# Second attention layer: the first products with tokens on partitions

## What was changed

`ok` is made with tokens on partitions. The masked scores become the weights and `etok` moves (64 columns in place of 128); in the second product the queries become the weights and `state_k` moves. Each head has a bank of its own (4 and 5). The result is no longer transposed. In its place `cinv` is transposed, right behind the state products and ahead of `nxt[2]`, and ScalarE copies it out of bank 5 (`cinv_tok`); TensorE waits for that copy before the first products. VectorE multiplies both banks by `cinv_tok` into `okn`, and the maximum and the subtraction read `okn`.

```diff
@@ ScalarE, act_pair
                 if nxt:
                     nxt[0]()
+                act.wait_ge(cinv_turned, it + 1)
+                act.wait_ge(okn_ready, primed(it))
+                nc.scalar.copy(cinv_tok, ps[:, 5, :]).then_inc(cinv_tok_ready, 1)
                 if before:
                     act_keep_o(it - 1, p - 1)
@@ VectorE, dve_pair
                 dve.wait_ge(ok_done, it + 1)
-                dve.wait_ge(cinv_ready, primed(it + 1))
-                nc.vector.tensor_tensor(okn, ps[:, 4, :], cinv, ALU.mult).then_inc(okn_ready, 1)
+                dve.wait_ge(cinv_tok_ready, it + 1)
+                nc.vector.tensor_tensor(okn.rearrange("p (c h m) -> p h c m", c=NCH, h=2),
+                                        ps[:, 4:6, 0:256].rearrange("p h (c m) -> p h c m", c=NCH),
+                                        cinv_tok.rearrange("p (c h m) -> p h c m", c=NCH, h=2), ALU.mult).then_inc(okn_ready, 1)
                 if nxt:
                     nxt[2]()
 
-                dve.wait_ge(ok_turned, it + 1)
-                nc.vector.reduce_max(top, ps[:, 5, :].rearrange("p (g m) -> p g m", m=64), axis=AX.X).then_inc(top_ready, 1)
+                dve.wait_ge(okn_ready, primed(it + 1))
+                nc.vector.reduce_max(top, okn.rearrange("p (g m) -> p g m", m=64), axis=AX.X).then_inc(top_ready, 1)
                 dve.wait_ge(top_ready, it + 1)
                 nc.vector.tensor_tensor(shifted.rearrange("p (g m) -> p g m", m=64),
-                                        ps[:, 5, :].rearrange("p (g m) -> p g m", m=64),
+                                        okn.rearrange("p (g m) -> p g m", m=64),
                                         top.unsqueeze(2).to_broadcast([128, 8, 64]), ALU.subtract).then_inc(shifted_ready, 1)
@@ TensorE, pe_pair
                 last.then_inc(dv_done, 1)
+                pe.wait_ge(cinv_ready, primed(it + 1))
+                for c in range(NCH):
+                    last = nc.tensor.transpose(ps[:, 5, c * 128:(c + 1) * 128], cinv[:, c * TOK:(c + 1) * TOK], ident[:, :])
+                last.then_inc(cinv_turned, 1)
                 if nxt:
                     nxt[2]()
                 if before:
                     turn_o(it - 1)
 
-                for c in range(NCH):
-                    if c == NCH - 1:
-                        pe.wait_ge(statek_ready, it * 3 + 3)
+                pe.wait_ge(cinv_tok_ready, it + 1)
+                for c in range(NCH):
                     for h in range(2):
                         m = slice(h * 64, (h + 1) * 64)
-                        w = slice(c * TOK, (c + 1) * TOK)
-                        nc.tensor.matmul(ps[m, 4, w], etok[:, c, m], am[:, h, c, :], start=(c == 0), stop=False)
+                        nc.tensor.matmul(ps[:, 4 + h, c * 64:(c + 1) * 64], am[:, h, c, :], etok[:, c, m],
+                                         start=(c == 0), stop=False)
+                pe.wait_ge(statek_ready, it * 3 + 3)
                 for c in range(1, NCH):
                     for h in range(2):
                         m = slice(h * 64, (h + 1) * 64)
-                        w = slice(c * TOK, (c + 1) * TOK)
-                        last = nc.tensor.matmul(ps[m, 4, w], state_k[m, c - 1, :], q_[j][m, w],
-                                                start=False, stop=(c == NCH - 1))
+                        last = nc.tensor.matmul(ps[:, 4 + h, c * 64:(c + 1) * 64], q_[j][m, c * TOK:(c + 1) * TOK],
+                                                state_k[m, c - 1, :], start=False, stop=(c == NCH - 1))
                 last.then_inc(ok_done, 1)
                 if nxt:
                     nxt[3]()
-                pe.wait_ge(okn_ready, it + 1)
-                for c in range(NCH):
-                    w = slice(c * TOK, (c + 1) * TOK)
-                    last = nc.tensor.transpose(ps[:, 5, w], okn[:, w], ident[:, :])
-                last.then_inc(ok_turned, 1)
                 if nxt:
                     nxt[4]()
                     nxt[5]()
```

More of the change, by code:

```diff
@@ L149, in build_program @@
         pc = view(T)
+        cinv_tok = view(T)
         state_k = view(3 * 64, "p (c m) -> p c m", c=3)
@@ L195, in build_program @@
             a_done a_masked k_turned e_turned ktok_ready etok_ready csum_ready cinv_ready
-            dv_done statek_ready statev_ready ok_done okn_ready ok_turned top_ready shifted_ready
+            dv_done cinv_turned cinv_tok_ready statek_ready statev_ready ok_done okn_ready top_ready shifted_ready
             pv_ready total_ready pv_turned pc_ready b_done b_masked o_done ssq1_ready total2_ready var1_ready
@@ L212, in build_program @@
          s_done, vg_done, q_ready, k_ready, s_clipped, e_ready, vg_read, gate_ready, a_done, a_masked,
-         k_turned, e_turned, ktok_ready, etok_ready, csum_ready, cinv_ready, dv_done, statek_ready,
-         statev_ready, ok_done, okn_ready, ok_turned, top_ready, shifted_ready, pv_ready, total_ready,
+         k_turned, e_turned, ktok_ready, etok_ready, csum_ready, cinv_ready, dv_done, cinv_turned, cinv_tok_ready, statek_ready,
+         statev_ready, ok_done, okn_ready, top_ready, shifted_ready, pv_ready, total_ready,
          pv_turned, pc_ready, b_done, b_masked, o_done, ssq1_ready, total2_ready, var1_ready, gain_ready,
@@ L227, in build_program @@
                   cinv_ready, pc_ready, total2_ready, var1_ready, k4t_copied, q4t_copied, enc_copied,
-                  enc_done, xt_b16_ready, res_ready, gate_up_rounded, b_masked, ot_ready, og_ready)
+                  enc_done, xt_b16_ready, res_ready, gate_up_rounded, okn_ready, b_masked, ot_ready, og_ready)
         def primed(count):
```

## The computation

```python
z = cumlogsumexp(s, axis=2); g = exp(z_prev - z); p = exp(s - z)
hk = hk * g_t[:, :, None, :] + k_t[..., None] * p_t[:, :, None, :]   # per token
okT = einsum('bhk,bhkm->bhm', q_t, hk)
pvT = softmax(okT, axis=-1)
hv = hv * g_t[..., None] + p_t[..., None] * v_t[:, :, None, :]
ovT = einsum('bhm,bhmv->bhv', pv_t, hv)
```

## Baseline

| what | value |
|---|---|
| median of 3 runs | 1320.59 us (1318.12 to 1321.45) |
| profiled execution | 1319.18 us |
| its span | 1317.4 us |
| TensorE matmul busy | 1133.9 us (86%) |
| VectorE busy | 877.5 us (67%) |
| ScalarE busy | 545.2 us (41%) |
| GpSimd busy | 97.4 us (7%) |

### One profiled run, no edit

How to read it: one execution, slowest core, us unless ns; L and a number is a source line. 1 busy time by engine, 2 the same in 40 slices (tenths; PEclk the granted TensorE clock), 3 DMA queues, 4 the chain that set the end, 5 groups by cost and what they waited for, 6 DMA issues and landing times.

```text
span 1317.4 us, 23621 instructions
## 1 busy us (share of the span) xinstructions
PE 1133.9 (86%) x8770; PEld 706.4 (54%) x8776; DVE 877.5 (67%) x1641; ACT 545.2 (41%) x1325; POOL 97.4 (7%) x79
## 2 busy tenths in 40 slices
PE   5678886765689998989998999998989998889997
PEld 3421113432356665756665766665766666746664
DVE  3821263888578887478887468887468888265554
ACT  3689993756233333123332223333223333123332
POOL 1100000000120000000000000000000000000000
PEclk8889998877789999999998999999999999989999
DMA  1302011212200000000000000000000003000000
GB/s 64 126 1 73 0 65 32 72 56 73 80 1 1 0 0 16 2 1 1 0 0 16 1 2 1 0 0 0 1 1 2 0 0 116 1 16 1 32 32 33
DMA packets 14702, 30.34 MB, mean 23 GB/s; under 512 B 9904, under 2 KB 10416, under 8 KB 13744
## 3 DMA queue, kind: packets, MB, share of 16 engines
q1 hardware_dynamic: 14640, 29.44, 6.5%
HBM read 21.05 MB, written 2.10 MB: 18 GB/s over the span
## 4 chain that ended last, share of the span: by engine, by line
issue 72%; POOL 1%; DMA 1%; DVE 0%; POOLq 0%; PE 0%; DVEq 0%; SPq 0%
DMA region_b_sb<-in_w_out 1%; PE ps L1165 0%; POOLq L398 0%; POOL region_b_sb L390 0%; POOL ln_rstd_sb L238 0%; POOL region_b_sb L396 0%; DVE x_sb L261 0%; DVE bn_sb L245 0%; DVE res_sb L739 0%; DVE moments_sb L252 0%; DVEq L33 0%; POOLq L402 0%; POOLq L393 0%; DVE ln_var_sb L255 0%; POOLq L237 0%
## 5 line engine op out<-in xcount | busy, mean ns | idle before, releaser
L1235 PE MATMUL ps<-region_a_sb 128*128 (+1 forms) x768 | 183.1, 382 | 3.2 <-DVE region_b_sb L807 3.2
L1220 PE MATMUL ps<-region_a_sb 128*128 128x512 f16 x576 | 141.8, 394 | 15.3 <-DVE region_a_sb L792 14.7
L455 ACT ACTIVATE region_b_sb<-ps 128x1024 f32<-128x1024 f32 x128 | 122.0, 1028 | 6.3 <-PE ps L1072 5.3
L545 ACT ACTIVATE region_a_sb<-ps 128x128 f32<-128x128 f32 x256 | 66.8, 293 | 125.2 <-PE ps L1351 125.2
L1235 PEld LDWEIGHTS ps<-region_a_sb 128*128 128x128 f16 x768 | 72.9, 98 | 79.5 <-issue 7.5
L826 DVE RECIPROCAL region_b_sb<-region_b_sb 128x512 f32<-128x512 f32 x32 | 107.3, 3353 | 1.1
L521 ACT CAST region_b_sb<-ps 128x1024 f32 (+1 forms) x32 | 32.4, 1012 | 182.3 <-PE ps L1248 182.3
L511 ACT ACTIVATE region_b_sb<-ps 128x256 f32<-128x256 f32 x128 | 49.2, 384 | 138.5 <-PE ps L1235 135.7
L396 POOL TENSOR_TENSOR region_b_sb<-region_b_sb,half_sb 128x8 f32<-128x8 f32 x32 | 52.4, 1638 | 646.7 <-DVE region_b_sb L912 646.7
L1220 PEld LDWEIGHTS ps<-region_a_sb 128*128 (+1 forms) x576 | 55.2, 101 | 76.5 <-issue 24.7
L1429 PE MATMUL ps<-region_b_sb,region_a_sb 128*128 128x512 f16 x384 | 86.2, 387 | 5.0 <-DVE region_b_sb L992 4.9
(11 more groups left out here) (168 smaller groups left out, 2005.3 us busy)
## 6 DMA issues: line engine op xcount, KB each, us to landing
w_out_sb<-in_w_all SPq DMA_DIRECT2D x8, 896.0 KB, 4.7
xs_sb<-x_sb SPq DMA_DIRECT2D x8, 512.0 KB, 3.1
region_b_sb<-in_w_ff SPq DMA_DIRECT2D x3, 1024.0 KB, 4.8
region_b_sb<-in_x_t SPq DMA_DIRECT2D x4, 512.0 KB, 3.6
x_sb<-in_x SPq DMA_DIRECT2D x1, 2048.0 KB, 7.7
region_b_sb<-region_b_sb SPq DMA_DIRECT2D x16, 128.0 KB, 2.4
region_b_sb<-in_w_out SPq DMA_DIRECT2D x1, 2048.0 KB, 8.0
region_a_sb<-in_w_ug SPq DMA_DIRECT2D x1, 2048.0 KB, 7.6
```

The lines of the kernel that those rows point to most:

```text
L455: nc.scalar.activation(probs[:, k % 4], ps[:, SCORE_BANKS[k]:SCORE_BANKS[k] + 2, :], ACT.Exp).then_inc(exp_done, 1)
L545: last = nc.scalar.activation(og[:, c, h, :], ps[:, 6 + h, c * DV:(c + 1) * DV], ACT.Square, accum_out=ssq1[:, 2 * c + h:2 * c + h + 1])
L1220: last = nc.tensor.matmul(ps[:, bank, :], columns_of(w, k, p, n * 128, 128), xp[:, k, :], start=(i == 0), stop=(i == len(products) - 1))
L1235: last = nc.tensor.matmul(ps[:, c % 2, :], xp[:, k, c * TOK:(c + 1) * TOK], columns_of(w, k, p, QKS, VG), start=(i == 0), stop=(i == len(p ...
```

## On the chip

| kernel | median us | runs |
|---|---|---|
| before | 1319.52 | 4, 1318.12 to 1321.45 |
| changed | 1354.53 | 4, 1354.19 to 1355.54 |

What follows compares the result with a forecast made beforehand. TensorE's own time per head pair and the last wait ahead of the second transposes were taken to bound the kernel. 0.45 + 0.2 = 0.65 us over about 31 pairs gave +20 us: 1340 us, range 1324 to 1356.

Steps and rivals of the forecast that it cites:

- the products' term: TensorE's masked-score and state products per head pair: swapped operands change their time by -0.05 to +0.6 us, likeliest +0.2.
- The second term: Transposes moved ahead of the first value projection: TensorE's filler starts 0.5 us sooner, then waits about 0.45 us a pair.
- The link named as the one that binds: VectorE's gate, taken before the maximum, waits for ScalarE after the first value projection, so the shorter chain brings nothing.
- ScalarE's copy: ScalarE's added copy was claimed to fit in its idle time; no separate cost was given.

## Review

### Why the prediction was right or wrong

The prediction was 1340 us (1324 to 1356), slower, as the sum of two terms for each of about 31 head pairs: the products a little dearer (+0.2 us, with bounds of -0.05 and +0.6), and the moved transposes +0.45 us through a new wait. The direction was right, and 1354.5 us lies inside the range by 1.5 us only. The measured size is 35 us, not 20, and 1.11 us a pair, not 0.65, so the range held although one of the two terms left its bounds.

**The main cause of the 35 us is the first products**, the masked scores times the exponentials. They take 1.83 us a pair from their start to the next in place of 1.02, and nothing hides it. With the new products alone, and the transposes left where they were, the kernel took 1340.8 us, 21 of the 35. The swap does three things to each of their 16 instructions: 128 weight columns in place of 64, 64 moving columns in place of 128, and no second head side by side, as the weights fill the whole array.

- With half of the moving columns the 16 took 1.80 us: at 128 weight columns the moving ones do not set the time, so halving them gave nothing.
- With half of the weight columns, in the state products too, they took 1.08 us and the whole kernel 1321.2: an instruction takes 1.83 / 16 = 114 ns with 128 and 1.08 / 16 = 68 ns with 64.
- The loss of two heads side by side counts too. Twelve products with 64 weight and 64 moving columns that run side by side take 0.45 us, 38 ns each, against the 68 ns of the same shape without it. That loss alone would have eaten what the shorter moving side gives (1.08 us against 1.02).
- Where the swap leaves two heads side by side it costs nothing: the state products (64 rows) took 0.81 us before and after.

So it takes both, the whole array for one head and 128 weight columns, to come from 1.02 to 1.83 us. A case with 64 weight and 128 moving columns that are not side by side was not run.

The Trainium skill ("TensorE: Matmul & The Clock Gate", section "LDWEIGHTS (loading the stationary operand)") says that the time of a weight load goes with its columns P, about P / 1.2 in ns, and not with its rows; by that rule 128 columns are 107 ns and 16 loads 1.71 us, an estimate. The trace is near that with 128 columns (114 ns from start to start, 1.83 us, and 1.80 with half of the moving ones) and further off with 64, which are 53 ns by the rule, an estimate, and took 68. The profile's own length of one load is longer, 192 ns in the median with 128 columns and 138 with 64.

**The step that failed is the size of the products' term.** The prediction took the first products from a group of before with 128 weight and 128 moving columns (16 instructions, 2.05 us, or 805.50 - 803.52 = 1.98 us from start to start) and let half of the moving columns bring it to 1.4 to 1.85 us; half of them brought 1.98 to 1.83 us, the top of that. It also let the state products fall from 0.87 us to 0.55 to 0.75, after a row with 64 weight and 64 moving columns. They stayed at 0.81 from start to start, since the queries have 128 weight columns; only with 64 of both did they take 0.50. Its own sum is slightly off as well: 1.95 to 2.60 against 1.96 is 0 to +0.64, not -0.05 to +0.6, and its likeliest +0.2 lies under the middle. It also compared the rows' modelled lengths, which run into the next group; against the 1.83 us that both groups had from start to start, its bounds would have been +0.12 to +0.77. Measured: +0.81 us a pair, beyond either.

**The second term held.** That the transposes cost half a microsecond in the new place (0.49), that they delay everything up to the first value projection, and that the gain of their absence turns into a wait behind the 18 instructions of the value projections (0.51 us by its row, foreseen 0.45) is what the trace shows. The moved transposes alone, with the products of before, made the kernel 8.3 us slower (ratio 1.0070, interval 1.0047 to 1.0094), +0.38 us a pair. After the change the stretch from the first value projection to the second transposes is bound by a chain over ScalarE and VectorE: reading that projection, gate, maximum, subtraction, exponential. It takes 4.66 us. Before, the stretch was 4.75 us, and there the chain and TensorE's own work ended together: the projections at 820.14, the exponential at 820.06. So half a microsecond taken from TensorE inside it brought 0.09.

**The link named as the one that binds was the right one.** With VectorE's gate of the first value projection behind the maximum and the subtraction, the changed kernel took 1333.6 us in place of 1354.5, and the stretch 4.03 us. But that order is no cure by itself. With the products of before it left the time at 1322.3 us, 1.0014 of the kernel before (0.9998 to 1.0030): there each pair takes 21.25 us against 20.96 before, as VectorE arrives late from the previous pair's output, the gate comes too late for the third value projection, and the stretch is 4.61 us. The wait for the exponential became a wait for a free bank.

**ScalarE's copy** of the transposed reciprocals takes 0.59 us in idle time, as foreseen: ScalarE had been idle for 92.4 us ahead of its 32 copies, and no wait of TensorE for it is among its long ones.

The new products alone (+21 us) and the moved transposes alone (+8.3) add up to 29.3 of the 35 us. Between the first and the last of the second transposes the traces give 33.3 of 34.6 us; most of the rest lies ahead of the pairs, where the executions differ by up to 5 us, and its cause stays open.

### What to carry to other kernels

When operands of f32 products are swapped, look at the weight columns and at what still runs side by side: halving the moving side brought nothing here at 128 weight columns, which cost 114 ns an instruction against 68 ns with 64, and two heads side by side had 38 ns each at 64 by 64. Before a step is taken out of a chain, look at what the next engine does ahead of it in its own list: a step hidden behind another wait gives nothing, and its work done earlier delays all that follows. Reordering a list can move a wait in place of removing it (here it removed one with the long products and moved it with the short ones); read the new first waiter in the trace.

### What the runs showed of the hardware

- Sixteen f32 products with 64 weight columns, 128 rows and 64 moving columns took 1.08 us one after the other on the same 64 partitions, hardly more than the 1.02 us that the old form took for 128 moving columns with two heads on different halves. With two heads on different halves and 64 moving columns, twelve took 0.45 us, 38 ns each in place of 68. With 128 weight columns it made no difference whether 64 or 32 columns moved (1.83 and 1.80 us).
- For products of 64 rows, two heads side by side, 12 instructions took 0.81 us with 64 weight and 128 moving columns, 0.81 with 128 and 64, 0.79 with 128 and 32, and 0.50 with 64 and 64: a long side of either kind was enough to set the pace.
- The idle time shown ahead of a matmul group can be too small: a wait of 0.51 us by its row was worth 0.63 us from start to start once it was gone.
